# Decoder layer on eight cores: the weighing ahead of the scores, and a reordered end

### What is the reference?

```python
x = x + lstm_attention(layernorm(x))           # LSTM over 56 steps; Gaussian weights; causal
x = x + cross_attention(layernorm(x), ctx)     # 16 heads of 64, 1500 context rows
x = x + ffn(layernorm(x))                      # 4 experts, top 1
# cross attention
compat  = einsum('nqhk,nlhk->nhql', q, k) / sqrt(64)
weights = softmax(compat, axis=3)
out     = einsum('nhqk,nkhv->nqhv', weights, v).reshape(N, ql, 1024) @ WO + bO
# ffn
idx = argmax(x @ W_router)
h   = gelu(einsum('th,ehi->tei', x, W1) + b1)
y   = layer_norm(onehot(idx) * h @ Wo + bo + x) * gamma + beta
```

### Which lines change?

Within a round the weighing of tile k - 17 stands right behind the LSTM step, ahead of the scores. GpSimd's part of the last unit is five tiles (four additions) in place of seven (six additions), and VectorE's six additions in place of four. The sums of the last unit stand behind the last weighing. The first FFN's four biases stand side by side, its first expert's product ahead of the spread of the reciprocals, and its start is one round later. One reciprocal is taken two rounds earlier. The wait for three loaded weights becomes three waits.

```diff
-LAST_POOL = 7
+LAST_POOL = 5
...
-        F = UNITS // 2 * CH + WEIGH_LAG + 9
+        F = UNITS // 2 * CH + WEIGH_LAG + 10
...
-        INVERT_AT = {k + (4 if n == SENT - 1 else 1): n for k, n in SUMS_AT.items()}
+        INVERT_AT = {k + (2 if n == SENT - 1 else 1): n for k, n in SUMS_AT.items()}
...
-                    sp.dma_start(wih[:], d["w_ih"]).then_inc(s["lstm_in"], 16)
-                    sp.dma_start(whh[:], d["w_hh"]).then_inc(s["lstm_in"], 16)
-                    sp.dma_start(headT[:], d["w_head"]).then_inc(s["lstm_in"], 16)
+                    sp.dma_start(wih[:], d["w_ih"]).then_inc(s["wih_in"], 16)
+                    sp.dma_start(whh[:], d["w_hh"]).then_inc(s["whh_in"], 16)
+                    sp.dma_start(headT[:], d["w_head"]).then_inc(s["head_in"], 16)
...
             def hidden_bias(h, n):
                 pe.wait_ge(s["chosen_done"], h + 1)
-                mm(hidden_ps(h, n), b1_sb[32 * n:32 * n + E, :], chosen[32 * n:32 * n + E, h, 0:NT[h]], start=True, stop=False, skip_group_check=True)
+                mm(hidden_ps(h, n), b1_sb[32 * n:32 * n + E, :], chosen[32 * n:32 * n + E, h, 0:NT[h]], start=(h == 1 or n > 0), stop=False, skip_group_check=True)
...
-                    m = mm(hidden_ps(h, n), w1_sb[:, e, 128 * n:128 * (n + 1)], masked[h][:, e, :], start=False, stop=(e == E - 1), skip_group_check=True)
+                    m = mm(hidden_ps(h, n), w1_sb[:, e, 128 * n:128 * (n + 1)], masked[h][:, e, :], start=(h == 0 and n == 0 and e == 0), stop=(e == E - 1), skip_group_check=True)
...
                 if k in STEP_AT:
                     lstm_step(STEP_AT[k])
                 beside(k, 0)
+
+                if k >= WEIGH_LAG:
+                    weigh(k - WEIGH_LAG)
                 if j == 2 and n == 1:
                     spread_max(0)
                 if k < SLOTS:
                     scores(k)
...
                 beside(k, 1)
-                if k == END - 1:
-                    sums(UNITS - 1)
-                if k >= WEIGH_LAG:
-                    weigh(k - WEIGH_LAG)
                 beside(k, 2)
+            sums(UNITS - 1)
+            need(pe, "copied", SLOTS)
+            experts(0, 0, (0,))
             spread_recip()
-            need(pe, "copied", SLOTS)
-            hidden_bias(0, 0)
-            experts(0, 0)
+            need(pe, "u_taken", UNITS - 1)
+
+            for n in range(MB):
+                hidden_bias(0, n)
+            experts(0, 0, (1, 2, 3))
             for n in range(4):
                 project(1, n)
-            hidden_bias(0, 1)
             experts(0, 1)
-            need(pe, "u_taken", UNITS - 1)
-            hidden_bias(0, 2)
             experts(0, 2)
             turn_tokens("3", xn3, 1, FFN_BANK)
-            hidden_bias(0, 3)
             experts(0, 3, (0, 1))
...
-            dve.wait_ge(s["lstm_in"], 48)
+            dve.wait_ge(s["wih_in"], 16)
             scale_gates(wih, 1.0)
             scale("1", resid, xn1, 0)
+            dve.wait_ge(s["whh_in"], 16)
             scale_gates(whh, 0.5)
+            dve.wait_ge(s["head_in"], 16)
```

More of the change, by code:

```diff
@@ L173, in decoder_layer @@
         s = {name: stack.enter_context(nc.semaphore("s_" + name)) for name in (
-            "x_in0 x_in1 lstm_in rows_in qk_in vo_in ctxT_in0 ctxT_in1 ctxT_in2 ctxT_in3 nat_in0 nat_in1 nat_in2 nat_in3 ffn_in out_stored "
+            "x_in0 x_in1 wih_in whh_in head_in rows_in qk_in vo_in ctxT_in0 ctxT_in1 ctxT_in2 ctxT_in3 nat_in0 nat_in1 nat_in2 nat_in3 ffn_in out_stored "
             "filler_made cleared identity_made ident_r_made ident_b_made ones_made minus_made indices_made index_step far_step hidden_made rel_step "
```

### What did one profiled run look like?

The page is one execution under the profiler, slowest core; times in us unless marked ns, Lnnn a source line. Parts: engine busy times, 40 slices in busy tenths (PEclk is TensorE's granted clock), DMA queues, the critical chain, the costliest instruction groups (busy, mean ns, idle before and its releaser), DMA issues.

```text
span 255.2 us, 4485 instructions; the slowest of 8 cores (251.5 to 255.2 us)
## 1 busy us (share of the span) xinstructions
PE 230.7 (90%) x1441; PEld 162.9 (64%) x1441; DVE 182.6 (72%) x529; ACT 143.0 (56%) x392; POOL 108.3 (42%) x129
## 2 busy tenths in 40 slices
PE   0767874999999999999999999999999999979993
PEld 0445654477566566678777777666756665548982
DVE  2566666456878987989879869857678988981142
ACT  3346566254766766766676757756356876903020
POOL 6300000100004563666666865864459587940210
PEclk9999999999999999999999999999999999995899
DMA  4899333683000000000330020320000042020000
GB/s 86 206 279 270 95 96 94 110 235 94 14 0 0 4 3 3 15 18 1 7 29 1 2 35 0 4 31 3 0 27 11 4 16 26 0 39 0 3 5 13
DMA packets 14745, 11.98 MB, mean 47 GB/s; under 512 B 1602, under 2 KB 13570, under 8 KB 14722
## 3 DMA queue, kind: packets, MB, share of 16 engines
q1 hardware_dynamic: 14722, 11.71, 22.6%
HBM read 11.58 MB, written 0.13 MB: 46 GB/s over the span
## 4 chain that ended last, share of the span: by engine, by line
PE 69%; DVE 13%; issue 5%; DMA 5%; ACT 3%; POOL 1%; SPq 1%; POOLq 0%; DVEq 0%
PE ps L586 24%; PE ps L621 22%; PE ps L493 6%; DMA ring<-ctxT 5%; PE ps L654 3%; DVE ring L1183 3%; PE ps L553 3%; PE ps L633 2%; PE ps L686 2%; DVE run_max L1194 2%; ACT cell_t L828 2%; DVE cell_parts L1066 1%; DVE lstm_h L1073 1%; ACT gate_act L822 1%; PE ps L600 1%
## 5 line engine op out<-in xcount | busy, mean ns | idle before, releaser
L447 POOL TENSOR_TENSOR prob_sum<-prob_sum,ring 125x416 f32<-125x416 f32 (+1 forms) x75 | 85.9, 1145 | 37.8 <-ACT ring L882 21.1
L621 PE MATMUL ps<-ring,ctx_nat 125*128 125x416 f32 (+1 forms) x192 | 87.2, 546 | 0.0
L878 ACT ACTIVATE ring<-ps 125x416 f32<-125x416 f32 (+1 forms) x96 | 51.8, 540 | 27.6 <-DVE run_max L1168 20.1
L1183 DVE TENSOR_TENSOR ring<-ring,ps 125x480 f32<-125x480 f32 (+2 forms) x114 | 60.7, 540 | 0.0
L882 ACT ACTIVATE ring<-ring 125x416 f32<-125x416 f32 (+1 forms) x96 | 54.4, 571 | 7.8 <-DVE ring L1183 7.7
L586 PE MATMUL ps<-q_hi,ctxT_hi 128*125 128x416 f32 (+1 forms) x96 | 55.7, 580 | 0.0
L1168 DVE TENSOR_TENSOR run_max<-run_max,ps 125x480 f32<-125x480 f32 (+2 forms) x77 | 45.1, 586 | 6.3 <-PE ps L586 5.7
L621 PEld LDWEIGHTS ps<-ring,ctx_nat 125*128 125x128 f32 x192 | 34.6, 190 | 7.9 <-issue 3.8
L586 PE MATMUL ps<-q_lo,ctxT_hi 128*125 128x416 f32 (+1 forms) x96 | 35.3, 367 | 0.0
L586 PE MATMUL ps<-q_hi,ctxT_lo 128*125 128x416 f32 (+1 forms) x96 | 35.1, 365 | 0.0
L493 PEld LDWEIGHTS ps<-lstm_h,whh 22*20 22x20 f32 x396 | 15.0, 100 | 30.6 <-DVE lstm_h L1073 27.6
(11 more groups left out here) (144 smaller groups left out, 272.9 us busy)
## 6 DMA issues: line engine op xcount, KB each, us to landing
ctx_nat<-ctx SPq DMA_DIRECT2D x4, 750.0 KB
ring<-ctxT SPq DMA_DIRECT2D x2, 750.0 KB, 12.2
w_sb<-w SPq DMA_DIRECT2D x1, 1024.0 KB
sum_recip<-recip_mem SPq DMA_DIRECT2D x4, 208.0 KB, 6.5
ctx_nat<-ctxT SPq DMA_DIRECT2D x1, 750.0 KB, 10.2
u_sum<-ctxT SPq DMA_DIRECT2D x1, 750.0 KB, 8.9
sum_recip<-recip_mem SPq DMA_DIRECT2D x3, 240.0 KB, 6.2
ring<-wqT SPq DMA_DIRECT2D x1, 512.0 KB, 5.8
```

The costliest lines, as they stand in the source:

```text
L447: g.tensor_tensor(summed, kept(c - 1) if j == 1 else summed, kept(c), ALU.add).then_inc(s["prob_added"], 1)
L621: mm(u_ps(n), ctx_nat[unit(n)[1]][0:CR, j, :], kept(c), start=(j == 0), stop=(j == CH - 1)).then_inc(s["weighted"], 1)
L878: a(kept(c), score_ps(c), ACT.Copy).then_inc(s["copied"], 1)
L1183: m = v.tensor_tensor(kept(c)[:, cols], kept(c)[:, cols], ps[0:CR, max_ps(n), cols], ALU.subtract)
```

### How long did it take before?

| | before |
|---|---|
| time, median of 3 | 258.09 us (257.41 to 259.35) |
| profiled execution | 256.96 us, span 255.2 us on core 3 |
| spans of the cores | 251.5 to 255.2 us |
| mean granted TensorE clock, core 3 | 0.985 |
| TensorE busy | 230.7 us (90%) |
| VectorE busy | 182.6 us (72%) |
| ScalarE busy | 143.0 us (56%) |
| GpSimd busy | 108.3 us (42%) |
| TensorE busy from 90 to 160 us | 70.0 us of 70.0 |
| TensorE busy from 222 to 229 us | 5.59 us of 7.0 |

### What was predicted before the run?

TensorE was taken to set the pace through the middle. From 258.1 us, 2.2 us for the end and 0.8 us for the clock came off and 0.3 us for bubbles was added: 255.4 us, range 253.2 to 258.0.

### What happened to the run time?

The edit cost 1.7% of the run time.

| | before | after |
|---|---|---|
| time, median of 3 | 258.09 us (257.41 to 259.35) | 262.31 us (261.61 to 262.58) |
| profiled execution | 256.96 us, span 255.2 us | 262.58 us, span 260.9 us |
| spans of the cores | 251.5 to 255.2 us | 255.5 to 260.9 us |

The ratio is 1.0171, with a 95% interval of 1.0116 to 1.0227: the change makes the kernel slower by 4.2 us, where 2.7 us less was forecast.

The account below looks back on a forecast made before the run.

Parts of the forecast that it names:

- The step that failed: Middle of the kernel: moving each weighing ahead of its round's scores only reorders TensorE's work; almost nothing expected.
- The strongest rival: Weighing waits for its exponential 0.1 to 0.2 us in 17 step rounds and at seven maxima: 3 to 4 us, about 259 us.
- 0.3 us for such waits: Charge of 0.3 us for TensorE bubbles in step rounds and where the spread follows its turn sooner.
- The end: From TensorE's wait for VectorE's joined sums onward: weighing, biases and first expert product together save 2.2 us.
- The weighing was to fill the wait ahead of the sums: At the end, the last weighing fills TensorE's 1.41 us wait for VectorE's joined sums: 0.8 us off the path.
- The four biases side by side: At the end, four separate biases become one group, 0.50 us against 0.46 us for one alone: about 1.1 us off.
- The first expert product in the reciprocals' wait: At the end, the first expert product moves into the wait for the reciprocals: about 0.3 us saved.
- Two more additions on VectorE: At the end, five uncontended additions of about 0.77 us replace three contended in 3.80 us: 0.1 us gained at most.
- The clock: Behind the wait at the end, a shorter idle stretch may shorten the slow-clock stretch: up to about 2.5 us, 0.8 counted.
- The start: Splitting the load wait starts the first LSTM step some 0.8 us sooner, but the context transfer then holds: 0 booked.

### Why was the prediction wrong?

**The step that failed: that moving each weighing ahead of its round's scores only reorders TensorE's work in the middle of the kernel and costs "almost nothing".** The main cause of the slowdown is exactly this order. With the weighing alone put ahead of the scores in the old kernel, the time went from 256.73 to 263.11 us (ratio 1.0221, interval 1.0168 to 1.0273); with it alone put back in the new kernel, the time was 254.67 us, below the old one's 256.73 us (0.9894, 0.9842 to 0.9946). From the first score to the last unit's sums a core at full clock takes 171.0 us before, 176.9 us after, and 170.6 us with the weighing put back. TensorE was busy through that stretch before (70.0 us of 70.0 from 90 to 160 us), and the forecast took the order for free. But the order was part of what kept it busy.

VectorE's round is driven by the scores, whose running maximum it takes; TensorE's weighing waits for the exponential that comes out of that round. Moving the weighing ahead of the scores leaves every wait between the two one product less of room. In a plain round there was room enough. At a change of unit there was not: there TensorE turns the unit's maximum (a transpose) and later spreads what VectorE found back over the rows, and VectorE, which works in order, stands still until the turn comes (1.94 us at the fifth, before and after alike). Subtraction and exponential come late behind it, and the weighing that needs them, the third behind the turn before, was now the second: it started 1.24 us after the exponential's end before and 0.05 us after it now. Of the 6.2 us between the changed order and the weighing put back, 2.8 us came back when turn and spread were put ahead of the weighing, another 0.6 us with the sums of a finished unit put ahead too; 2.8 us stayed. Of these a 0.9 us wait of TensorE for the FFN's tokens is seen; the cause of the rest stays open.

**The strongest rival had the mechanism, at the wrong price and partly in the wrong place.** It said that the weighing would wait for its exponential in the 17 rounds with an LSTM step and at seven maxima, for 3 to 4 us and 259 us. In the step rounds the 0.1 us of margin was just enough: the exponential ended at 87.06 us, the weighing began at 87.14 us, and the last LSTM step started at 104.2 us against 104.4 us. The loss is around the changes of unit, where the scores fall behind those of the kernel with the weighing put back by 0.7 to 2.6 us at a time. The forecast charged 0.3 us for such waits; the loop lost 5.8 us.

**The end: 2.2 us forecast, 1.5 us measured** (on cores at full clock, from the last sums to the end of the span 23.4 us before, 21.9 us after). Term by term:
- The weighing was to fill the wait ahead of the sums and take 0.8 us off the path. It can fill the wait: with the weighing put back behind the scores, the last one still ahead of the sums, 0.66 us of it were left. In the whole change the wait was as long as before (1.41 us on the slowest core before, 1.44 us after), because VectorE's chain to the joined sums had grown, as the last point tells. What the path gained either way is that the weighing no longer stands between the sums and the spread of their reciprocals: from the start of the one to the start of the other 1.72 us became 1.25 us, so 0.5 us.
- The four biases side by side were to save 1.1 us. They take 0.48 us where one took 0.46 us, and from the start of the projection of the second half to the end 1.0 us were saved (19.4 us, then 18.4 us). This term was right. The Trainium skill says in "TensorE: Matmul & The Clock Gate", section "Part 3: Packing small matmuls — row/col tiling", that products whose operands lie in different groups of 32 partitions run at once; these four do lie so in the code, and the trace agrees with 0.48 us for eight instructions.
- The first expert product in the reciprocals' wait was to save 0.3 us. From the spread of the reciprocals to the projection 2.35 us became 2.25 us: 0.1 us.
- Two more additions on VectorE were to cost nothing and gain 0.1 us at most, since GpSimd is done sooner (though five of 0.77 us, as forecast, are 3.85 us and not less than the 3.80 us of three). From the first to the join they took 4.92 us before and 4.71 us after, a gain of 0.2 us: additions took 1.44 us beside GpSimd's and 0.66 us without. That they cost nothing was right. The Trainium skill says in "SBUF — State Buffer", section "Who interferes with whom", that a VectorE instruction with two SBUF inputs contends with a GpSimd instruction that reads SBUF; the trace agrees with these two lengths.
- Not foreseen: the reciprocal taken two rounds earlier made VectorE wait 0.85 us for sums that had fallen behind a weighing. The stretch from the last turn to the last sums, which counts to the loop, grew from 16.2 to 16.9 us. With the weighing put back and the earlier reciprocal kept it took 16.2 us (a wait of 0.09 us), and with the weighing alone put ahead and the reciprocal left where it was 16.2 us too: it takes both.

**The clock: 0.8 us counted, nothing gained.** The bet was that a shorter idle stretch ahead of the last sums would shorten the stretch at half clock behind it. In the whole change the idle stretch did not get shorter. About half clock behind it was seen on two cores before and on six after (0.55 over 7 us on the slowest), and costs such a core some 3 us: from the last sums to the end 24.8 us on core 1 of the changed kernel, 21.9 us on core 0. With the weighing put back the idle stretch was 0.66 us, and only two of the eight cores fell to half clock behind it, at 1.7 us each (23.5 us against 21.9 us). One profiled execution does not prove the bet, but it speaks for it.

**The start: 0 booked.** The first LSTM step was forecast 0.8 us sooner and came 0.4 us sooner (6.6 us, then 6.2 us, median of the cores); the first score came at 57.5 us, then 57.3 us. One core waited 2.6 us for the context and had its first score at 59.2 us; with the weighing put back all first scores lay between 56.4 and 57.0 us with the same start, so no cause in the change was shown for it.

### What carries over to other kernels?

In a loop over tiles with a lag, moving a consumer ahead of the producer within a round shortens the lag, even where no count in the code changes; ask for each wait between two engines how much room it has, and ask it in the tightest round (a change of unit, a round with other work beside it), not in the plain one. That an engine was busy throughout did not show here that its order was free. And where an engine works in order, try the small product that another engine waits for ahead of the large one that nobody waits for: here it gave back 3.4 of 6.2 us. Look at each place that it moves in: at the first change of unit, where no weighing runs yet, the same move made TensorE wait 1.30 us in place of 0.56 us.

### What did the runs show of the hardware that was not expected?

The same program in one execution had TensorE at full clock on some cores and at about half clock on others in the same stretch of the end, behind the same idle time of 1.4 us: in the window from 236 to 243 us after the change the granted clock was 1.00 on core 0 and 0.55 on core 1. What decides it for one core is open. Over the six kernels, one profiled execution each, it went with the length of the idle time: behind 1.4 to 1.5 us ahead of the last sums 18 of 32 cores fell to half clock, behind 0.6 to 0.7 us 3 of 16. At the first change of unit it was 12 of 16 cores behind 1.3 us and 5 of 32 behind 0.6 us.
